# A post-norm attention block on one core: first products of the next sequence ahead of the queries, transposes among the second products, one more step of lag

**Profiler page.** The page is one execution under the profiler, slowest core; times in us unless marked ns, Lnnn a source line. Parts: engine busy times, 40 slices in busy tenths (PEclk is TensorE's granted clock), DMA queues, the critical chain, the costliest instruction groups (busy, mean ns, idle before and its releaser), DMA issues. The chain is left out here.

```text
span 4445.2 us, 90412 instructions
## 1 busy us (share of the span) xinstructions
PE 3683.0 (83%) x24287; PEld 2540.0 (57%) x24288; DVE 3435.7 (77%) x11665; ACT 3004.6 (68%) x6252; POOL 1424.5 (32%) x1501
## 2 busy tenths in 40 slices
PE   8999629539999999999999947878788778787887
PEld 6888516315555555555555536666665566666655
DVE  6888514448888888888888758989896789898966
ACT  2222314359989989898899847777774478787844
POOL 1222250343444444444444442323231122222212
PEclk9999769769999999999999979999998899999988
DMA  1000121110000000000000000000000000000001
GB/s 29 9 9 8 56 102 48 43 29 0 8 2 6 2 5 5 3 7 0 7 2 3 0 22 1 0 0 0 0 0 10 6 1 0 0 0 0 0 0 38
DMA packets 62150, 51.42 MB, mean 12 GB/s; under 512 B 8749, under 2 KB 54738, under 8 KB 61778
## 3 DMA queue, kind: packets, MB, share of 16 engines
q1 hardware_dynamic: 57938, 41.78, 3.0%
q0 software_dynamic: 4096, 8.40, 0.6%
HBM read 32.32 MB, written 17.83 MB: 11 GB/s over the span
## 5 line engine op out<-in xcount | busy, mean ns | idle before, releaser
L293 PE MATMUL bank<-a_hid,a_w_f 128*128 128x512 f32 x1024 | 481.2, 592 | 0.0
L350 ACT ACTIVATE a_hid<-bank,a_cols 128x512 f32<-128x512 f32 x512 | 350.2, 688 | 100.1 <-PE bank L46 98.7
L880 ACT ACTIVATE l_pb<-l_sm,l_nmx 128x128 f32<-128x128 f32 x1024 | 398.4, 391 | 5.3 <-DVE l_nmx L984 2.1
L401 DVE TENSOR_SCALAR a_xn<-bank,a_mv,a_rstd 128x128 f32<-128x128 f32 x1024 | 349.9, 404 | 59.2 <-POOL a_rstd L482 51.2
L1126 POOL TENSOR_TENSOR l_rs<-l_ss,l_mhalf 128x16 f32<-128x16 f32 x128 | 375.4, 2933 | 10.7
L480 POOL TENSOR_SCALAR a_ve<-a_mv 128x4 f32<-128x4 f32 x256 | 58.7, 229 | 934.9 <-DVE a_mv L75 925.0
L1124 POOL TENSOR_SCALAR l_ss<-l_ss 128x16 f32<-128x16 f32 x128 | 32.3, 253 | 1014.3 <-DVE l_ss L1014 1014.3
L745 PE MATMUL bank<-ident_sb,l_qn 128*128 128x128 f32 x1024 | 181.8, 305 | 179.6 <-DVE l_qn L1002 172.8
L44 PE MATMUL bank<-l_w_qkv_lo,l_hs_hi 128*128 128x512 f32 x384 | 203.8, 531 | 106.9 <-DVE l_hs_lo L999 106.9
L70 DVE BATCH_NORM_STATS2 a_st<-bank 128x6 f32<-128x128 f32 x1024 | 224.0, 281 | 68.2 <-PE bank L255 48.9
L482 POOL TENSOR_TENSOR a_rstd<-a_ve,a_mhalf 128x4 f32<-128x4 f32 x256 | 265.6, 1038 | 21.4
(11 more groups left out here) (286 smaller groups left out, 11392.3 us busy)
## 6 DMA issues: line engine op xcount, KB each, us to landing
x_sorted<-nr_zeros SPq DMA_DIRECT2D x8, 576.0 KB, 5.5
ex_xin<-x_sorted SPq DMA_DIRECT2D x72, 64.0 KB, 1.8
y_sorted<-ex_yo SPq DMA_DIRECT2D x72, 64.0 KB, 1.6
l_xt<-in_L_attn_hidden_states SPq DMA_DIRECT2D x64, 64.0 KB, 1.8
a_w_f<-in_L_attn_Wf SPq DMA_DIRECT2D x16, 256.0 KB, 2.7
out_x<-n_xn SPq DMA_DIRECT2D x16, 256.0 KB, 2.3
ex_w<-in_L_ffn_W SPq DMA_DIRECT2D x8, 256.0 KB, 4.5
ex_b<-in_L_ffn_b SPq DMA_DIRECT2D x1, 2048.0 KB, 17.6
```

Source lines behind the costliest of these rows:

```text
L293: mm = pe.matmul(bank[:, F, :], w_f2[:, f, :], hid[:, f, :], start=(f == 0), stop=(f == FT - 1))
L350: act.activation(hid[:, f, :], bank[:, H + f % 2, :], ACT.Gelu_apprx_tanh, bias=col_f1(in_block[FF], f)).then_inc(h_done, 1)
L401: last = dve.tensor_scalar(dst[:, c, :], tiles(src)[:, c, :], mv[:, i, c, 0:1], rstd[:, i, c:c + 1], ALU.subtract, ALU.mult)
L880: a = act.activation(pb[:, (c + lag) % 2, h, :], sm[:, h, :], ACT.Exp, bias=nmx[:, h:h + 1], accum_out=psum[:, (c + lag) % 2, h:h + 1])
```

**Timings so far.**

| | before |
|---|---|
| median of 3 runs | 4447.9 us |
| the profiled execution | 4447.0 us, span 4445.2 us |
| TensorE busy | 3683.0 us (83%) |
| VectorE busy | 3435.7 us (77%) |
| ScalarE busy | 3004.6 us (68%) |
| GpSimd busy | 1424.5 us (32%) |
| mean granted TensorE clock | 0.94 |

**Task.**

```
q, k, v = x @ Wq + bq, x @ Wk + bk, x @ Wv + bv
Q, K = elu(q) + 1, elu(k) + 1
KV   = sum over positions of K * v          # one row per sequence
Ksum = sum over positions of K
V    = Q * KV / (Q * Ksum + 1e-6)
x = layernorm(gelu(V @ Wo + bo) + x) * ln1_s + ln1_b
h = gelu(x @ Wf1 + bf1)                     # 512 hidden features
x = layernorm(gelu(h @ Wf2 + bf2) + x) * ln2_s + ln2_b
```

**Change tried.** The names of the lags get one more member, so that the feed-forward's input (FF_IN) is its own stage and the second norm lies 8 steps behind the queries. On TensorE the first products 0 and 1 of a sequence are issued one step earlier, after the second products of the sequence ahead and before the queries; the first transposes of the second norm go behind first products 2 and 3, those of the first norm between the second products, and the first norm's transposes back between keys and values. VectorE's list is put in another order: attention weights of the older sequence, the first norm's eviction, the query sum, the split of the norm's output, then the second norm's statistics, the first norm's statistics, the second norm, the key and value reductions, and the first norm last. GpSimd's list is turned the same way. The operations and their sizes stay the same.

```diff
-    QKV, ACTS, Z, WO, LN1, FF, FF_OUT, LN2 = range(8)
+    QKV, ACTS, Z, WO, LN1, FF_IN, FF, FF_OUT, LN2 = range(9)
...
@@ TensorE, step
-            if there[LN1]:
-                pe.wait_ge(y1_done, done(at - LN1))
-                pe.wait_ge(x1_done, done(at - LN1 - 1))
-                transposes(T1, [y1[:, c * P:(c + 1) * P] for c in range(C)], t1_mm)
-            if there[LN2]:
-                pe.wait_ge(y2_done, done(at - LN2))
-                pe.wait_ge(x_done, at + (B - LN2))
-                transposes(T2, [y2[:, c * P:(c + 1) * P] for c in range(C)], t2_mm)
...
-                pe.wait_ge(x1_split, done(at - FF))
-                first_products(range(2))
             if there[WO]:
...
                 pe.matmul(bank[:, F, :], w_o[:, :], qv[:, seq(n, WO), :], start=True, stop=True).then_inc(o_mm, 1)
             if there[FF]:
-                first_products(range(2, FT))
+                first_products(at - FF, range(2, FT))
+            if there[LN2]:
+                pe.wait_ge(y2_done, done(at - LN2))
+                pe.wait_ge(x_done, at + (B - LN2))
+                transposes(T2, [y2[:, c * P:(c + 1) * P] for c in range(C)], t2_mm)
...
                 second_products(range(2))
             if there[LN1]:
-                pe.wait_ge(xn1_done, done(at - LN1))
-                transposes(T1, [xn1[:, c, :] for c in range(C)], u1_mm)
+                pe.wait_ge(y1_done, done(at - LN1))
+                pe.wait_ge(x1_done, done(at - LN1 - 1))
+                transposes(T1, [y1[:, c * P:(c + 1) * P] for c in range(C)], t1_mm)
             if there[FF]:
                 second_products(range(2, FT)).then_inc(f2_mm, 1)
+            if there[FF_IN]:
...
+                pe.wait_ge(x1_split, done(at - FF_IN))
+                first_products(at - FF_IN, range(2))
             if there[LN2]:
                 pe.wait_ge(xn2_done, done(at - LN2))
                 transposes(T2, [xn2[:, c, :] for c in range(C)], u2_mm)
...
                 pe.matmul(bank[:, KB, :], w_qkv[:, 1, :], x, start=True, stop=True).then_inc(qk_mm, 1)
+            if there[LN1]:
+                pe.wait_ge(xn1_done, done(at - LN1))
+                transposes(T1, [xn1[:, c, :] for c in range(C)], u1_mm)
+            if there[QKV]:
                 pe.wait_ge(kv_done, done(at - ACTS))
                 pe.matmul(bank[:, VB, :], w_qkv[:, 2, :], x, start=True, stop=True).then_inc(v_mm, 1)
@@ VectorE, step (moved lines, their operations unchanged)
+            if there[WO]:          # v: qv = zz * nva + va, was at lag Z behind the query sum
...
+            if there[FF_IN]:       # x1 = T1 * ln1_s + ln1_b, was at lag LN1 behind the norms
...
+            if there[Z]:           # query sum and the reciprocals, were at lag ACTS
...
+            if there[FF_IN]:       # x1_hi, x1_lo
...
+            if there[LN2]:
+                dve.wait_ge(t2_mm, done(at - LN2))
+                layer_stats(dve, g, tiles(T2), st[:, 1], mv[:, 1], bn2_done, done(at - LN2), mv2_done)
+            if there[LN1]:
+                dve.wait_ge(t1_mm, done(at - LN1))
+                layer_stats(dve, g, tiles(T1), st[:, 0], mv[:, 0], bn1_done, done(at - LN1), mv1_done)
+            if there[LN2]:
+                dve.wait_ge(rs2_done, done(at - LN2))
+                dve.wait_ge(u2_mm, done(at - LN2 - 1))
+                norm(T2, xn2, 1, xn2_done)
             if there[ACTS]:        # kk, ex, junk, rks: the key and value reductions
...
+            if there[LN1]:
+                dve.wait_ge(rs1_done, done(at - LN1))
+                dve.wait_ge(u1_mm, done(at - LN1 - 1))
+                norm(T1, xn1, 0, xn1_done)
```

More of the change, by code:

```diff
@@ L260, in step, with first_products, second_products @@
             there = [has(blk, n, lag) for lag in range(LN2 + 1)]
-            if there[LN1]:
-                pe.wait_ge(y1_done, done(at - LN1))
-                pe.wait_ge(x1_done, done(at - LN1 - 1))
-                transposes(T1, [y1[:, c * P:(c + 1) * P] for c in range(C)], t1_mm)
-            if there[LN2]:
-                pe.wait_ge(y2_done, done(at - LN2))
-                pe.wait_ge(x_done, at + (B - LN2))
-                transposes(T2, [y2[:, c * P:(c + 1) * P] for c in range(C)], t2_mm)
-            def first_products(tiles_of_hidden):
+            def first_products(j, tiles_of_hidden):
                 for f in tiles_of_hidden:
-                    pe.wait_ge(h_done, part_done(at - FF, f - 2))
+                    pe.wait_ge(h_done, part_done(j, f - 2))
                     cut = slice(f * P, (f + 1) * P)
                     split_matmul(pe, bank[:, H + f % 2, :], (w_f1_hi[:, cut], w_f1_lo[:, cut]), (x1_hi[:, :], x1_lo[:, :])).then_inc(h_mm, 1)
[L275 to L278, removed]
-                pe.wait_ge(x1_split, done(at - FF))
-                first_products(range(2))
+            def second_products(tiles_of_hidden):
+                for f in tiles_of_hidden:
+                    pe.wait_ge(h_done, part_done(at - FF, f))
+                    mm = pe.matmul(bank[:, F, :], w_f2[:, f, :], hid[:, f, :], start=(f == 0), stop=(f == FT - 1))
+                return mm
             if there[WO]:
@@ L288, in step @@
             if there[FF]:
-                first_products(range(2, FT))
[L290 to L294, removed]
+                first_products(at - FF, range(2, FT))
[3 more added lines that the diff above has]
+                transposes(T2, [y2[:, c * P:(c + 1) * P] for c in range(C)], t2_mm)
             if there[FF]:
+                if isinstance(n, int) and n == FF:
+                    pe.wait_ge(wf_in, (blk + 1) * 16)
                 if there[WO]:
@@ L302, in step @@
             if there[LN1]:
-                pe.wait_ge(xn1_done, done(at - LN1))
-                transposes(T1, [xn1[:, c, :] for c in range(C)], u1_mm)
+                pe.wait_ge(y1_done, done(at - LN1))
+                pe.wait_ge(x1_done, done(at - LN1 - 1))
+                transposes(T1, [y1[:, c * P:(c + 1) * P] for c in range(C)], t1_mm)
             if there[FF]:
                 second_products(range(2, FT)).then_inc(f2_mm, 1)
+            if there[FF_IN]:
+                if isinstance(n, int) and n == FF_IN:
+                    pe.wait_ge(w_f1_split, blk + 1)
+                pe.wait_ge(x1_split, done(at - FF_IN))
+                first_products(at - FF_IN, range(2))
             if there[LN2]:
@@ L406, in step @@
             there = [has(blk, n, lag) for lag in range(LN2 + 1)]
[L407 to L422, removed]
+            if there[WO]:
+                old = bass.ds(seq(n, WO), 1)
+                dve.wait_ge(z_done, done(at - WO))
+                dve.wait_ge(va_done, done(at - WO))
+                dve.tensor_scalar(qv[:, seq(n, WO), :], zz[:, :], nva[:, old], va[:, old], ALU.mult, ALU.add).then_inc(v_done, 1)
@@ L423, in step @@
+            if there[FF_IN]:
+                j, k, b = at - FF_IN, seq(n, FF_IN), block_of(blk, n, FF_IN)
                 dve.wait_ge(u1_mm, done(j))
                 dve.tensor_scalar(xw[:, k, :], bank[:, T1, :], col("ln1_s", b), col("ln1_b", b), ALU.mult, ALU.add).then_inc(x1_done, 1)
+            if there[Z]:
+                j, k, b = at - Z, seq(n, Z), block_of(blk, n, Z)
+                one = bass.ds(k, 1)
+                dve.wait_ge(e_done, done(j))
+                dve.scalar_tensor_tensor(out=qv[:, k, :], in0=ex[:, 0, :], scalar=1.0, in1=re[:, 0, :],
+                                         op0=ALU.add, op1=ALU.add).then_inc(q_done, 1)
+                dve.wait_ge(coef, done(j))
+                apart(dve, g)
+                dve.reciprocal(rks[:, one], rks[:, one]).then_inc(rec, 1)
+                dve.wait_ge(rec, done(j))
+                dve.tensor_tensor(va[:, one], kvsum[:, one], rks[:, one], ALU.mult)
+                dve.scalar_tensor_tensor(out=nva[:, one], in0=kvsum[:, one], scalar=-1.0,
+                                         in1=rks[:, one], op0=ALU.mult, op1=ALU.mult).then_inc(va_done, 1)
@@ L425, in step @@
+            if there[FF_IN]:
+                j, k = at - FF_IN, seq(n, FF_IN)
                 dve.wait_ge(x1_done, done(j))
@@ L430, in step @@
                 dve.tensor_tensor(x1_lo[:, :], xw[:, k, :], x1_hi[:, :].bitcast(F32), ALU.subtract).then_inc(x1_split, 1)
-            if isinstance(n, int) and n == FF - 1 and there[QKV]:
+            if isinstance(n, int) and n == FF_IN and there[QKV]:
                 dve.wait_ge(w_f1_in, (blk + 1) * 16)
@@ L485, in step @@
             at = blk * B + n
[L486 to L489, removed]
             if has(blk, n, FF_OUT):
@@ L493, in step @@
                 pool.tensor_tensor(y2[:, :], ffo[:, :], xw[:, seq(n, FF_OUT), :], ALU.add).then_inc(y2_done, 1)
+            if has(blk, n, LN2):
+                rs(1, mv2_done, ve2_done, rs2_done, done(at - LN2))
+            if has(blk, n, LN1):
+                rs(0, mv1_done, ve1_done, rs1_done, done(at - LN1))
             if has(blk, n, WO):
```

**Predicted.** A new ring through TensorE (6.7 us) and VectorE (5.85 us) was to set the step at 12.55 to 12.65 us, costing 35 us over about 122 steps plus perhaps 5 at the drain: 4482 us, range 4415 to 4508.

**Outcome.** New time over old: 1.0528, so slower.

| | before | after |
|---|---|---|
| median | 4448.1 us (4 runs) | 4684.1 us (4 runs, 4680.6 to 4684.7) |
| ratio | | 1.0528, 95% interval 1.0510 to 1.0547 |
| span of the profiled execution | 4445.2 us | 4682.4 us |
| TensorE busy | 3683.0 us (83%) | 3706.8 us (79%) |
| VectorE busy | 3435.7 us (77%) | 3608.4 us (77%) |

The kernel became 236 us slower. The number of instructions on the data is the same, yet VectorE is busy 173 us longer and GpSimd 100 us: some of their operations take longer than before.

A forecast was written before the change was run, and what follows sets the result against it.

The forecast's parts named there:

- "Slower": Whole kernel: slower by over 0.2%, chance 0.64; predicted 4482 us.
- 35 us in the steps: Attention stage: some 0.3 us more a step over about 122 full steps, 35 us in all.
- VectorE's part of the new ring: Attention step on VectorE: statistics 1.33, second norm 1.4, key and value reductions 1.69, first norm 1.4; 5.85 us together.
- The ring itself: Attention step: TensorE 6.7 us and VectorE 5.85 us in one chain of waits, 12.55 to 12.65 us a step.
- the old waits: Attention step: queries' 0.48 us wait for ScalarE's relu and hidden activation's 0.73 us for TensorE's first products should both go.
- the drain: End of the pipeline: the extra step of lag adds perhaps 5 us.
- The other side: If VectorE's ring is shorter, TensorE's 11.65 to 11.8 us bounds the step: about 4385 us; faster by over 0.2%: 0.25.

**Why the prediction was wrong.**

The kernel took 4684.1 us instead of 4448.1; forecast were 4482, with a range of 4415 to 4508. "Slower" was right, a 236 us loss instead of 34 was not. (The prediction's own terms, 35 us in the steps and 5 at the end, add up to 4488 rather than 4482.)

**The main cause, which the prediction didn't have: GpSimd's two residual adds fall on VectorE's operations in the new order, and VectorE is held up.** Two operations that read only SBUF grew. The query clamp (`a_ex`, which bounds the queries' exponential) took 1.45 us on the mean instead of 0.42 (128 times: 131.6 us more). The low part of the split (`a_x_lo`, the norm's output less its high part) took 1.19 instead of 0.69 (64.2 us more; about 1.8 us in some steps, 0.69 in the others). With both adds cut from 512 columns to 4 and nothing else altered, the changed kernel took 4497.6 us: 186.5 of the 236 us were the adds. The same cut in the kernel before left it at 4450.1, so short adds alone give nothing. Nor do the adds hold up anything by their length in the new order: between 1200 and 2200 us of the kernel after, the profile has no engine waiting for either add. Of GpSimd's results VectorE waits for the norm's deviation alone, 0.28 us a step (20.1 us in 71 steps), as with the adds cut (22.0 us in 79), and ahead of it GpSimd waits for VectorE:

```profile
POOL a_ve L486 <- DVE a_mv L75: 95.3, 71, 3.1
DVE a_xn L404 <- POOL a_rstd L488: 20.1, 71, 0.4
```

With all the work kept and only the attention output's add put ahead on GpSimd, so that it runs beside the second norm, which reads PSUM, the clamp fell to 0.44 us and the kernel to 4594.6.

The two met through GpSimd's in-order list. Before, both adds were over ahead of both operations:

```profile
1699.88 1.27 POOL L493 TENSOR_TENSOR a_y<-a_ffo,xw_all 128x512 f32<-128x512 f32 x1
1701.11 1.27 POOL L497 TENSOR_TENSOR a_y<-a_att,xw_all 128x512 f32<-128x512 f32 x1
1703.22 0.69 DVE L430 TENSOR_TENSOR a_x_lo<-xw_all,a_x_hi 128x512 fp32r<-128x512 f32 x1
1704.70 0.42 DVE L445 TENSOR_SCALAR a_ex<-a_ex 128x512 f32<-128x512 f32 x1
```

After, the attention output's add stands behind the first norm's deviation, which ends when VectorE has come to its reductions, and in the step at 1714 us starts 0.03 us ahead of the key reduction that precedes the clamp. The other add is released by the second norm's transposes, which follow the same two first products that release the split on VectorE: in the steps looked at it starts within 0.03 us of the low part, and the one whose record starts first takes its usual time.

The Trainium skill, page "SBUF — State Buffer", section "SBUF: two separate sides", says that VectorE and GpSimd share a port pair that is an exclusive lock for the whole instruction, taken by VectorE's operations in a two-port mode, or with two SBUF inputs against a GpSimd operation that reads SBUF. The trace agrees for the low part (two SBUF inputs): it took 1.79 us beside an add of 1.27, and 0.69 where it was first, with the add then at 1.80. By the recorded starts the key reduction (two SBUF inputs as well) does not fit: it started 0.03 us behind the add and still took 0.68 us, and the add 1.83. So a start in the profile does not settle which of the two goes first when they lie this close.

**The step of the prediction that failed** is the sum of VectorE's part of the new ring. A ring is a chain of waits that comes back to its own start one step later, and VectorE's part of it was put at 5.85 us of statistics, second norm, reductions and first norm. Its terms were right as the trace before had them, but were carried into an order in which GpSimd works beside them. In the step after, the reductions from the key reduction's start to the first norm's start took 2.74 us (1713.99 to 1716.73) where 1.69 was summed; that alone is 1.05 us a step. The split, whose low part is the other operation that grew, had no place in the summed ring at all.

**The ring itself was right in kind and a little too long.** The prediction said that the old waits (0.48 us of the queries for ScalarE, 0.73 us of ScalarE for first products) would go, and that a ring from the first norm through its transposes, values, output product, first products, second products and back to VectorE would make the step 12.55 to 12.65 us. After, both waits are gone and TensorE waits 1.64 us for the first norm. With the adds cut, the timeline has 12.52 us from step to step, and from the first value reduction to the last 12.45 on the mean (962.6 to 2544.1, 127 steps), against 12.24 before (963.0 to 2518.0). In detail the ring runs through the split and GpSimd's deviation for the second norm rather than through the first norm's statistics: the split waits for the last first product, and the second norm stands 0.33 us for the deviation. The two branches differ by little:

```profile
1711.90 1.37 DVE L406 TENSOR_SCALAR a_xn<-bank,a_mv,a_rstd 128x128 f32<-128x128 f32 x4 [0.33 <-POOL a_rstd L490]
```

With the adds cut and the values' product issued ahead of the first norm's transposes back, and so taken out of the ring, the kernel took 4451.4 us, 46 us less, and its steps 12.07 us: so the ring did set the step. But it carries only half of what the adds leave. With the adds cut, the steps take 26.5 us more than before (1581.5 against 1555.0), where 35 were forecast, and the drain, below, takes 26 us more. That the sum of the two comes near the forecast loss is partly luck. With the values moved too, the steps are 22 us shorter in all than before the change, and the longer drain takes that back.

**A term too small: the drain,** the time in which the last sequences leave the pipeline. The extra lag was put at 5 us, without a sum. From the last value reduction to the last transposes back the kernel before needs 53.1 us (2518.0 to 2571.1), the one after 81.6 (2727.1 to 2808.7), 79.2 with the adds cut, and 77.5 (2497.0 to 2574.5) with the values moved too. Behind the last value reduction the second norm's evictions followed each other six times at about 9 us, and now seven times at about 12 us. So the parts add up: 207 us in the steps (1762.3 against 1555.0 us from first to last value reduction) and 28.5 in the drain make 236.

**The other side** of the prediction, that TensorE's own 11.65 us bound the step and the kernel gets faster, didn't come about. With the adds cut and the values moved the step was still 12.07 us. By that kernel's timeline a ring through ScalarE's eviction, its table load and the feed-forward's activation holds it there; no run shows this.

**What to carry to other kernels.**

When an order of work is altered, add up the new ring from the durations of the trace, but then lay the operations of VectorE and GpSimd that both read SBUF side by side as the new order will place them: a duration measured without a neighbour doesn't hold beside one. An add that moves behind another wait on GpSimd can cost more than the waits that the change removes. A further step of lag isn't one short step at the end; count the drain with the latency of a whole dependent step. Where the adds were cut and the values moved, it took back all that the shorter steps had gained.

**What the runs showed that was not expected.**

The stall goes both ways and touches very short operations. Cut to 4 columns, the attention output's add took 0.20 us in the kernel before and 0.69 on the mean in the kernel after, where it meets the key reduction; with the full add put ahead on GpSimd, the deviation's first 128x4 operation took 0.83 us instead of 0.23 where it met the same reduction. And the key reduction, which started 0.03 us after the add by the trace, kept its 0.68 us, while the clamp right behind it lost 1.06: as if the add got its turn between two back-to-back operations of VectorE.

With the add starting within 0.03 us of the low part, the kernel after ran in two rhythms: about 14.5 us a step around 1230 us, where the low part lost, and 13.5 us around 1720 us, where it won.
